# Cross-attention and routed experts on one core: ten dense routed steps ahead of the row blocks, block numbers read four at a time, ranks in another bank, all queues in a new order

**Trace summary.** How to read it: one execution, slowest core, us unless ns; L and a number is a source line. 1 busy time by engine, 2 the same in 40 slices (tenths; PEclk the granted TensorE clock), 3 DMA queues, 4 the chain that set the end, 5 groups by cost and what they waited for, 6 DMA issues and landing times.

```text
span 392.2 us, 5197 instructions
## 1 busy us (share of the span) xinstructions
PE 290.1 (74%) x1536; PEld 217.7 (56%) x1536; DVE 201.8 (51%) x556; ACT 164.1 (42%) x328; POOL 171.6 (44%) x186
## 2 busy tenths in 40 slices
PE   7999999989979756520507398766667876977796
PEld 6646675866658545320404264655656754654475
DVE  2575665755672957320161566322222238786974
ACT  2656756656465502401323245244344542332341
POOL 1267755766452303777871015100000048878551
PEclk9999999999998975885557979698898996999999
DMA  6999500002000000211110853023232143534610
GB/s 191 254 278 357 177 0 2 1 5 77 3 1 2 0 1 0 95 54 44 43 47 18 263 158 117 25 56 102 63 107 72 59 116 97 150 75 121 177 38 28
DMA packets 29947, 34.05 MB, mean 87 GB/s; under 512 B 2656, under 2 KB 21600, under 8 KB 29792
## 3 DMA queue, kind: packets, MB, share of 16 engines
q1 hardware_dynamic: 27008, 27.94, 24.2%
q0 software_dynamic: 2048, 4.20, 3.8%
q10 hardware_dynamic: 864, 1.57, 1.2%
HBM read 24.33 MB, written 9.37 MB: 86 GB/s over the span
## 4 chain that ended last, share of the span: by engine, by line
PE 47%; POOL 14%; DVE 14%; issue 12%; DMA 7%; ACT 4%; DVEq 0%; ACTq 0%; POOLq 0%
POOL xs_dram L638 7%; DMA o_T<-y_dram,slot_at 6%; PE bank L1750 6%; PE bank L1667 4%; PE bank L1710 4%; PE bank L1669 4%; PE bank L1668 4%; PE bank L1738 4%; PE bank L1962 3%; PE bank L1901 3%; PE bank L1938 3%; POOL o_T L649 2%; PE bank L1779 2%; PE bank L1940 2%; PE bank L1939 2%
## 5 line engine op out<-in xcount | busy, mean ns | idle before, releaser
L1667 PE MATMUL bank<-mT_hi,we_hi 128*128 128x512 f32 x80 | 43.3, 541 | 20.3 <-DVE x_T L1368 16.1
L612 POOL TENSOR_TENSOR k_T<-x_T,k_T 128x512 f32<-128x512 f32 x12 | 16.9, 1411 | 80.1 <-DVE x_T L1368 80.0
L891 ACT ACTIVATE x_T<-bank 128x512 f32<-128x512 f32 x40 | 23.8, 597 | 44.2 <-PE bank L1669 36.5
L649 POOL DMA_INDIRECT o_T<-y_dram,slot_at x32 | 32.2, 1006 | 8.9 <-issue 6.4
L638 POOL DMA_INDIRECT xs_dram<-xm_keep,slot_at x32 | 31.2, 975 | 9.2 <-issue 9.2
L1667 PEld LDWEIGHTS bank<-mT_hi,we_hi 128*128 128x128 f32 x80 | 16.7, 208 | 31.9 <-DVE x_T L1368 19.8
L1668 PE MATMUL bank<-mT_lo,we_hi 128*128 128x512 f32 x80 | 34.2, 428 | 0.0
L1669 PE MATMUL bank<-mT_hi,we_lo 128*128 128x512 f32 x80 | 34.0, 425 | 0.0
L1750 PEld LDWEIGHTS bank<-vo,o_T 128*128 128x128 f32 x256 | 31.1, 197 | 4.8 <-issue 3.8
L1750 PE MATMUL bank<-vo,o_T 128*128 128x128 f32 x256 | 32.9, 283 | 0.3 <-issue 0.3
L1938 PE MATMUL bank<-we_hi,mT_hi 128*128 x47 | 17.5, 373 | 20.8 <-DVE mT_lo L1451 18.6
(11 more groups left out here) (186 smaller groups left out, 752.3 us busy)
## 6 DMA issues: line engine op xcount, KB each, us to landing
k_T<-comb_dram SPq DMA_DIRECT2D x32, 256.0 KB, 3.3
xs_dram<-xm_keep SPq DMA_DIRECT2D x1, 3008.0 KB, 25.9
act_lo<-xs_dram SPq DMA_DIRECT2D x11, 256.0 KB, 3.9
y_dram<-w_in SPq DMA_DIRECT2D x11, 256.0 KB, 2.4
w_in<-in_w_gu SPq DMA_DIRECT2D x3, 768.0 KB, 4.2
w_in<-in_w_dn SPq DMA_DIRECT2D x1, 1152.0 KB, 18.5
w_in<-in_w_attn ACTq DMA_DIRECT2D x4, 256.0 KB, 5.4
w_in<-in_w_attn SPq DMA_DIRECT2D x2, 512.0 KB, 7.8
```

Source lines behind the costliest of these rows:

```text
L649: pool.indirect_dma_start(yk[m % YK_RING], None, y_dram[:], bass.IndirectOffsetOnAxis(ap=slot_at[:, t, k:k + 1], axis=0)).then_inc(yk_load ...
L891: a.activation(silu[n % 2], h_bank[n % 2][:], ACT.Silu).then_inc(silu_ready, 1)
L1667: pe.matmul(dst, w_hi, m_hi, start=start, stop=False)
```

**Old kernel.**

| what | value |
|---|---|
| median of three runs | 392.17 us (389.9 to 392.33) |
| profiled execution: time, span | 393.92 us, 392.2 us |
| mean granted clock of TensorE | 0.887 |
| busy PE, DVE, ACT, POOL | 290.1, 201.8, 164.1, 171.6 us |
| DMA | 34.05 MB in 29947 packets, mean 87 GB/s |

**Reference program.**

```python
# 2048 tokens (32 x 64) of width 128; 8 heads; 16 routed experts in 4 groups, 2 shared, F = 128
def attention_layer(query, key, value, mask):         # key = value = context, 64 keys for a sequence
    q, k, v = (einsum over 8 heads of 128)
    A = softmax(q k^T, masked)
    x = layernorm(value + (A v) @ Wo) * gamma[0] + beta[0]
    return layernorm(x + relu(x @ W1 + b1) @ W2 + b2) * gamma[1] + beta[1]

def ffn(x):
    scores = sigmoid(x @ router_w.T)                   # the 2 best of 4 groups, then 4 of 16 experts
    topk_idx, tw = route(scores + bias)
    combine = (one_hot(topk_idx, E) * tw[..., None]).sum(1)
    y = einsum('etf,efd->etd', silu(x @ gate_w) * (x @ up_w), down_w)
    routed = einsum('etd,te->td', y, combine)
    return routed + silu(x @ sh_gate_w) * (x @ sh_up_w) @ sh_down_w

x = x + attention_layer(layernorm(x), ctx, ctx, mask)
x = x + ffn(layernorm(x))
```

**Modification.**

1. `PRE` goes from 14 to 16: ten dense routed steps stand ahead of the blocks instead of eight, and 24 steps behind them instead of 26.
2. The expert numbers of a group of blocks are read by one multi-register load instead of four single loads with bounds checks.
3. The ranks use bank 1 instead of the post bank, the turned chunks 2 and 3 use bank 6, and `same` moves into `x1_T`; the waits follow.
4. The copies of finished blocks (`take_rows`) move from ScalarE to VectorE.
5. POOL weighs steps 28 to 36 alone; before, it weighed every second step from 14 on. Only steps 28 to 36 are split into high and low halves for TensorE's three-pass product. The steps from 16 to 27 are weighed by VectorE and multiplied unsplit. 20 gathers stand ahead of POOL's first weighing.
6. All queues (SP, POOL, ScalarE, VectorE, TensorE) are written out in another order. Among others the inverse roots of the last chunks stand between the first 15 dispatches, not between the last ones.

```diff
-PRE = 14
+PRE = 16
+POOL_FROM = 28
...
-        same = rank_room[:, 1200:1200 + ST * TOPK * NE].rearrange("p (t k e) -> p t k e", k=TOPK, e=NE)
+        same = x1_T[:].rearrange("p (t k e) -> p t k e", k=TOPK, e=NE)
...
+        rank_bank = bank[1]
...
-            return "dve" if n < PRE or n % 2 else "pool"
+            return "pool" if POOL_FROM <= n < N - 3 else "dve"
...
-            return n >= PRE and n < N - 3 and (not weighted(n) or weigher(n) == "pool")
+            return POOL_FROM <= n < N - 3
...
-        xm_bank = [post_bank] * CH
+        xm_bank = [post_bank, post_bank, bank[6], bank[6]]
...
@@ POOL's queue @@
+            split_lo(4)
+            split_lo(5)
             normalise_probs(15)
...
-            split_lo(3)
-            split_lo(4)
+            dispatch(0, 1)
...
+            dispatch(4, 5)
             inverse_root(1, 3)
-            split_lo(5)
+            dn_low(0)
             inverse_root(2, 2)
+            dispatch(5, 6)
+            dispatch(6, 7)
             add_b2(3)
+            dispatch(7, 8)
+            inverse_root(3, 2)
+            dispatch(8, 9)
+            dispatch(9, 10)
+            dispatch(10, 11)
+            inverse_root(2, 3)
...
+            dispatch(14, 15)
+            inverse_root(3, 3)
+            dispatch(15, 16)
...
-            dispatch(0, 16)
-            inverse_root(3, 2)
-            dispatch(16, 22)
-            inverse_root(2, 3)
-            dispatch(22, 30)
-            inverse_root(3, 3)
-            dispatch(30, 32)
...
-            for n in range(PRE, N):
-                if weighted(n) and weigher(n) == "pool":
-                    weigh(n)
-                while gathered < 2 * (n - PRE + 1) and gathered < ST * TOPK:
-                    gather(gathered)
-                    gathered += 1
+            gather(0)
...
+            gather(19)
+            weigh(28)
+            gather(20)
+            weigh(29)
+            weigh(30)
...
@@ VectorE @@
-                before = post_bank[:, 0:ST * NE].rearrange("p (t e) -> p t e", e=NE)
-                count = post_bank[:, ST * NE:(ST + 1) * NE]
+                before = rank_bank[:, 0:ST * NE].rearrange("p (t e) -> p t e", e=NE)
+                count = rank_bank[:, ST * NE:(ST + 1) * NE]
...
+            def take_rows(p):
+
+                v.wait_ge(y_full, p + 1)
+                g = p // 2
+                if p == 0:
+                    v.wait_ge(gu_lo_ready, NX // 2)
+                if g >= Y_RING:
+                    v.wait_ge(y_stored[g % Y_RING], 16 * (g // Y_RING))
+                w, at = pair_blocks(p) * P, p % 2 * GU
+                v.tensor_copy(y_out[g % Y_RING][:, at:at + w], y_bank[:, 0:w]).then_inc(y_taken, 1)
...
@@ TensorE @@
-                for b in range(group_blocks(g)):
-                    expert[4 * g + b] = pe.value_load(block_expert[0:1, 4 * g + b:4 * g + b + 1],
-                                                      min_val=NSH, max_val=NX - 1)
+                _, held = nc.values_load_multi_w_load_instructions(
+                    block_expert[0:1, 4 * g:4 * g + 4], engines=[mybir.EngineType.PE], min_val=NSH, max_val=NX - 1,
+                    skip_runtime_bounds_check_because="name_blocks clamps each number to the routed experts")
+                for b in range(4):
+                    expert[4 * g + b] = held[b]
...
             turn_probs(15)
+            ranks()
...
             ffn_down(2)
-            ranks()
...
+            up(6)
+            up(7)
+            up(8)
+            up(9)
+            up(10)
+            down(6)
...
```

More of the change, by code:

```diff
@@ L480, in _ @@
             store_combine(0)
[L481 to L497, removed]
+            load_weights(0)
@@ new lines, in _ @@
+            load_weights(1)
+            load_weights(2)
+            load_weights(3)
+            load_weights(4)
+            load_weights(5)
+            load_weights(6)
+            load_weights(7)
+            load_weights(8)
+            load_weights(9)
+            load_weights(10)
+            load_weights(11)
+            load_weights(12)
+            load_weights(13)
+            load_rows(0)
+            load_rows(1)
+            load_rows(2)
+            load_rows(3)
+            load_rows(4)
@@ new lines, in _ @@
+            load_rows(5)
+            load_weights(14)
+            store_rows(0)
+            load_rows(6)
+            load_rows(7)
+            load_rows(8)
+            load_weights(15)
+            load_rows(9)
+            store_combine(1)
+            store_rows(1)
+            store_rows(2)
+            store_rows(3)
+            load_weights(16)
+            load_rows(10)
+            store_rows(4)
+            store_rows(5)
+            store_rows(6)
+            load_rows(11)
+            load_weights(17)
@@ new lines, in _ @@
+            store_rows(7)
+            store_rows(8)
+            store_rows(9)
+            store_rows(10)
+            store_rows(11)
+            load_weights(18)
+            load_weights(19)
+            load_weights(20)
+            load_weights(21)
+            load_weights(22)
+            load_weights(23)
+            load_weights(24)
+            load_weights(25)
+            load_weights(26)
+            load_weights(27)
+            load_weights(28)
+            load_weights(29)
+            store(2)
@@ new lines, in _ @@
+            dispatch(15, 16)
+            dispatch(16, 17)
+            dispatch(17, 18)
+            dispatch(18, 19)
+            dispatch(19, 20)
+            dispatch(20, 21)
+            dispatch(21, 22)
+            dispatch(22, 23)
+            dispatch(23, 24)
+            dispatch(24, 25)
+            dispatch(25, 26)
+            dispatch(26, 27)
+            dispatch(27, 28)
+            dispatch(28, 29)
+            dispatch(29, 30)
+            dispatch(30, 31)
+            dispatch(31, 32)
@@ new lines, in _ @@
+            gather(1)
+            gather(2)
+            gather(3)
+            gather(4)
+            gather(5)
+            gather(6)
+            gather(7)
+            gather(8)
+            gather(9)
+            gather(10)
+            gather(11)
+            gather(12)
+            gather(13)
+            gather(14)
+            gather(15)
+            gather(16)
+            gather(17)
+            gather(18)
+            gather(19)
+            weigh(28)
+            gather(20)
+            weigh(29)
@@ L765, in _ @@
+            weigh(30)
+            gather(21)
+            gather(22)
+            weigh(31)
+            gather(23)
+            gather(24)
+            weigh(32)
+            weigh(33)
+            weigh(34)
+            weigh(35)
+            gather(25)
+            gather(26)
+            weigh(36)
+            gather(27)
+            gather(28)
+            gather(29)
+            gather(30)
+            gather(31)
+            dn_low(4)
         @block.scalar
@@ L1147, in _ @@
[L1147 to L1152 removed]
+            rows_high(1)
+            gate_rows(0)
+            gate_rows(1)
+            rows_high(2)
+            gate_rows(2)
+            turned_act(0)
+            gate_rows(3)
+            turned_act(1)
+            rows_high(3)
+            gate_rows(4)
+            turned_act(2)
@@ new lines, in _ @@
+            turned_act(3)
+            gate_rows(5)
+            rows_high(4)
+            gate_rows(6)
+            turned_act(4)
+            gate_rows(7)
+            rows_high(5)
+            turned_act(5)
+            gate_rows(8)
+            turned_act(6)
+            gate_rows(9)
+            turned_act(7)
+            rows_high(6)
+            gate_rows(10)
+            turned_act(8)
+            gate_rows(11)
+            turned_act(9)
+            rows_high(7)
+            turned_act(10)
@@ new lines, in _ @@
+            gate_rows(12)
+            gate_rows(13)
+            rows_high(8)
+            turned_act(11)
+            gate_rows(14)
+            turned_act(12)
+            turned_act(13)
+            gate_rows(15)
+            rows_high(9)
+            turned_act(14)
+            gate_rows(16)
+            gate_rows(17)
+            turned_act(15)
+            turned_act(16)
+            rows_high(10)
+            gate_rows(18)
+            turned_act(17)
+            gate_rows(19)
+            turned_act(18)
@@ new lines, in _ @@
+            gate_rows(20)
+            turned_act(19)
+            rows_high(11)
+            gate_rows(21)
+            gate_rows(22)
+            turned_act(20)
+            turned_act(21)
+            gate_rows(23)
+            turned_act(22)
+            turned_act(23)
+            gate(16)
+            gate(17)
+            gate(18)
+            gate(19)
+            gate(20)
+            gate(21)
+            gate(22)
+            gate(23)
+            copy_out(2)
+            gate(24)
+            gate(25)
@@ new lines, in _ @@
+            gate(26)
+            gate(27)
+            gate(28)
+            gate(29)
+            gate(30)
+            gate(31)
+            act_high(28)
```

(280 more changed lines are left out.)

601 lines of the change are left out of this document (288 added, 313 removed).

**Forecast.** Behind about 145 us the kernel was taken as bound by chains, not TensorE's work; gains of 23 (dispatch stretch), 13 (blocks) and 10 (dense steps behind) make 46, so 392 less 46 is 346 us, 8 in 10 between 332 and 366.

**Effect.** Change in run time: -21.6%.

| | before | after |
|---|---|---|
| median | 391.03 us (387.78 to 392.33, 4 runs) | 305.94 us (304.42 to 308.64, 4 runs) |
| ratio | | 0.7841, 95% interval 0.776 to 0.7923 |
| span of the profiled execution | 392.2 us | 305.3 us |
| mean granted clock of TensorE | 0.887 | 0.964 |
| busy PE, DVE, ACT, POOL | 290.1, 201.8, 164.1, 171.6 us | 275.0, 206.9, 151.5, 169.4 us |

The account below looks back on a forecast made before the run.

Parts of the forecast that it names:

- the three places: Stretch with the dispatches up to the blocks, 23 us gained; the blocks, 13; the dense steps behind them, 10.
- The first step that failed: Ahead of the dispatches: slot numbers taken at 146.1 us, dispatches beginning some 12 us earlier, last inverse root at about 178 us.
- the order up to 145 us: Up to about 145 us TensorE is nearly full, so the new order there is worth nothing either way.
- first term: Dispatch stretch: last root behind fifteen dispatches instead of thirty, so the routed dense steps begin some 28 us earlier.
- The second: what two more dense steps cost: Ahead of the blocks: two more dense steps at about 2.3 us each give 5 us back.
- First gain: Up to the start of the blocks: they begin near 221 us with the rows in place, 23 us gained.
- The third: the reads: Blocks: one load for four leaves a third of 23.5 us, 16 gained, less about 3 for VectorE's copies: 13.
- The fourth: behind the blocks: Dense steps behind the blocks: 24 steps at 2.6 us each, 62 us instead of 72.2, 10 gained.
- The rival that did not come: Late slot numbers hold all normalisations, VectorE paces over 3.5 us a step: about 402 us; slower by over 1% given 0.02.

**Why the prediction was wrong in size.**

**The main cause.** Most of the measured 85 us come from two queues that made TensorE stand. In POOL's queue the last normalisations (their inverse roots run on POOL) stood behind the indirect DMAs that scatter the rows (the dispatches) and behind slot numbers that came late: from 120 us to TensorE's turn of the last token chunk it took 86.9 us before and 40.3 after, 46.6 less. With the two steps that make the slot numbers (ranks on TensorE, placing on VectorE) and POOL's order put back together on the changed kernel, that turn went back by 37.7 us and the kernel took 336.7 us instead of 305.9. The second is TensorE's own queue, stopped by the reads of the expert numbers: with four single loads instead of the multi-register load the changed kernel took 330.8 us, 24.9 more. The two make 55.6 us if they add, which no run tried.

**What was right.** The direction, the three places and their ranking. Moving the last inverse root out from behind the dispatches, reading the numbers at once and regrouping the weighings were each forecast as a gain. The first two are one each; the third gave 4.5 us alone, with an interval from 1.8 to 7.3. Put together on the kernel before, the three gave 56.4 us (390.7 to 334.4), more than the 46 forecast for the whole change. The last root ran at 177.8 us there, and the forecast had put it at about 178, but this confirms nothing: the root stood behind ten dispatches in that run, a place chosen to reach that time, and not behind fifteen that start 12 us earlier, as the forecast had it.

**The first step that failed: when the slot numbers exist.** The forecast took the order up to 145 us as worth nothing and its first term as 28 us of earlier dense steps (its own estimate for the last root, 203.8 to 178, gives 26). It kept the slot numbers near 146 us and counted only a quicker start of the dispatches, 12 us, and fewer of them ahead of the last root. But the diff moves the ranks (sums on TensorE that say which place each token has among the rows of its expert) ahead of an attention product, a projection and the second feed-forward product of chunk 2, into another bank, and the placing, which makes slot numbers of them on VectorE, ahead of the sum that waits for that feed-forward product. The numbers came at 127.5 us, 18.6 earlier, and the first dispatch 0.5 us later, against 16.8 us before. With only ranks and placing put back, the changed kernel took 316.4 us, 10.4 more, with the slot numbers 10.6 us and the last chunk's turn 11.1 us later. The other 8 us are left for the rest of the new order, which had 713 products done by 120 us instead of 678 and began the feed-forward part of chunk 2 at 118.1 us instead of 131.5. So the order ahead of 145 us was not neutral, although the last attention products of both kernels start within 0.2 us of each other, at 127.3 and 127.5 us. With only the last three roots put back behind 16, 22 and 30 dispatches the changed kernel took 320.8 us, 14.9 more. With both put back and POOL's queue wholly as before the change it took 30.7 more. The term was 28 and measured 46.6.

**The second: what two more dense steps cost.** The forecast gave 5 us back for them. Eight steps took 33.9 us before and ten take 33.9 after: TensorE was idle 8.4 us of the stretch before (33.9 less 25.5 busy) and 4.1 after (33.9 less 29.8), so the added work went into standing time. First gain therefore 46.6, not 23. That nothing was lost is in part luck, and something was left: one weighing on VectorE lasted 8.19 us instead of 0.69 in this stretch, while POOL split weights in six operations in a row. With the roots alone put back no weighing lasted over 2 us, and the same ten steps took 28.8 us; with ranks, placing and POOL's order put back they took 27.5. Up to 5 or 6 us are still to be had there, an estimate from these stretches; no run moved the splits alone.

**The third: the reads.** The forecast left a third of 23.5 us of standing time, 16 gained, and took 3 off for the block copies on VectorE, 13 net. It was 24.2, and with the single loads put back the kernel lost 24.9. With the multi-register load TensorE had no idle time at the place in the seventh group of four blocks where single loads stopped it for 2.4 us, and the longest wait for nothing that the profile shows is 0.9 us in the whole stretch. Behind it stood a term that the forecast did not have: the stops also held the granted clock down. In the blocks it was 0.88 before, 0.91 with single loads put back, and 0.99 after, and 1.00 when the multi-register load was put into the kernel before. TensorE's busy time in the blocks was 50.3 us with single loads and 43.4 after: 7 us that the forecast had not priced. One and the same product (L2245 with the single loads) took 0.41 us at 214.51 us and 0.28 at 218.39. The Trainium skill, "TensorE: Matmul & The Clock Gate", section "HAM oscillation — how this bites in real kernels", tells of a loop whose repeated waits throw the array back to the low clock again and again. The waits of its example are for DMAs and longer; the trace agrees in that repeated stops, here for register loads, went with the lower clocks just named. A cost of the copies on VectorE was not isolated: TensorE waited 1.3 us for them in the blocks.

**The fourth: behind the blocks.** Forecast 10, measured 16.1 (81.5 to 65.4). The forecast said that gathers no longer stand between the weighings, but only the first 20 of 32 stand ahead of them. The rule of who weighs, alone on the kernel before, gave 4.5 us. Two steps fewer at the 2.78 us of before make 5.6, an estimate. The other 6 us are in part a matter of the cut: before the change three pairs' last products ran behind it, up to 316.1 us. Counted from the last product of the blocks the stretch went from 76.1 to 65.4 us, 10.7 less, and rule and steps make 10.1 of it. No run separated the order of gathers, additions and splits.

**The rival that did not come.** The forecast's way to a slower kernel was that dispatches ahead of the roots let late slot numbers hold all normalisations. That coupling exists: with the ranks put back POOL stood 18.4 us for the slot numbers with the roots behind it, and nearly the whole delay reached the end. It did not hurt because the same change made the numbers early. VectorE did not set a pace of over 3.5 us a step either: up to the last products the 24 steps took 57.5 us, 2.4 each, with VectorE busy for 43.8.

**What stays open.** 9 us of the first stretch (the last chunk's turn was at 198.0 us with ranks, placing and POOL's queue put back, at 207.0 before). They belong to the new order of the other queues, which was not divided further; the 33 more products done by 120 us, 4.9 us of busy time, may be about half of them, which is argued and not shown. Whether it is POOL's splits that stretched VectorE's weighing was not tried either; the three traces only show the two together.

**What to carry to other kernels.**

Where one engine issues many indirect DMAs, count its issue time (here 1.26 us each, 32 of them, 40 us in all) as time for which everything later in its queue stands: put the small steps that another engine's chain hangs on between the first few, and move up the work that produces the indices. In pricing such a move, follow each reordered producer back to its own inputs: the gain is from the earliest start that the new order permits, not from the old one. A scalar read in TensorE's queue is a stop of the whole array with the clock as a second price; read several at once. And look at what two engines do side by side when work is moved up: here POOL's splits met a weighing on VectorE that lasted twelve times as long as elsewhere.

**What the runs showed of the hardware.**

- Four single register loads with their checks in TensorE's queue cost it some 2.1 us for a group before the change (23.5 us in 11 waits, the longest 2.6); one load of four registers left no idle time on the array at the same place. Whether the loads or the checks are the greater part was not tried.
- An indirect DMA of 128 rows mostly holds POOL's queue for 0.96 us, and the next one starts 0.30 us later. The Trainium skill, "DMA: Bandwidth & Descriptors", section "Anatomy of one DMA — SWDGE (gpsimd) path", puts a fixed cost of about 2 us on a transfer of this path and most of it in the receipt from the target memory. The trace agrees: the 32 dispatches of the kernel after landed 2.4 us after their issue, by the median. The 1.26 us between issues are a cost of the issuing queue.
- From 120 us to the last chunk's turn TensorE was busy for 40.0 of 86.9 us before, at a granted clock of 0.70, and for 28.8 of 40.3 us after, at 0.96.
- A multiplication of two tiles on VectorE took 0.69 us as a rule and 8.19 us beside six two-operand operations of POOL in a row, ending 0.5 us after the last of them. The same was seen with the single loads put back (6.95 us) and with the ranks put back (8.17 us), each time ending 0.5 us after POOL's last. No run separated the cause.
